# Indirect DMAs issued without a bound on their indices

**Profiler page.** The page is one execution under the profiler, slowest core; times in us unless marked ns, Lnnn a source line. Parts: engine busy times, 40 slices in busy tenths (PEclk is TensorE's granted clock), DMA queues, the critical chain, the costliest instruction groups (busy, mean ns, idle before and its releaser), DMA issues.

```text
span 662.8 us, 16691 instructions
## 1 busy us (share of the span) xinstructions
PE 422.2 (64%) x5533; PEld 307.6 (46%) x5533; DVE 338.5 (51%) x1273; ACT 250.7 (38%) x743; POOL 368.9 (56%) x578
## 2 busy tenths in 40 slices
PE   3899999999987036513999689930077743876000
PEld 3788888888875012102676567620044311333000
DVE  2568888888885037995443264411054231754232
ACT  0425445444442010001677357720067821674000
POOL 2234544544541114777760477776777777772773
PEclk9899999999997555555999779985589965999555
DMA  7113244344369759725895558779978734886332
GB/s 207 45 38 92 82 128 134 94 126 134 98 231 415 273 139 223 202 77 150 251 292 171 166 175 247 226 255 416 381 232 274 253 99 158 270 285 221 105 93 59
DMA packets 58840, 124.55 MB, mean 188 GB/s; under 512 B 12999, under 2 KB 30965, under 8 KB 56533
## 3 DMA queue, kind: packets, MB, share of 16 engines
q1 hardware_dynamic: 46325, 88.43, 42.7%
q0 software_dynamic: 10880, 22.30, 11.2%
q10 hardware_dynamic: 1568, 12.98, 4.8%
HBM read 71.74 MB, written 51.94 MB: 187 GB/s over the span
## 4 chain that ended last, share of the span: by engine, by line
POOL 18%; issue 15%; DMA 13%; PE 13%; ACT 4%; DVE 4%; SPq 1%; ACTq 1%; POOLq 1%; DVEq 0%
POOL xs L1140 9%; POOL G L1145 9%; PE PB L625 8%; DMA m<-W 5%; PE PB L607 4%; DMA G<-ys,IDX 3%; DMA zs<-ROOM 2%; ACT ROOM L746 1%; ACT XBT L738 1%; ACT X L341 1%; DMA ROOM<-xs 1%; ACTq L328 1%; ACT W L341 0%; ACT G L341 0%; DMA G<-zs,IDX 0%
## 5 line engine op out<-in xcount | busy, mean ns | idle before, releaser
L607 PE MATMUL PB<-CST,ROOM 128*96 128x128 f32 (+1 forms) x396 | 76.1, 307 | 83.4 <-issue 45.8
L625 PE MATMUL PB<-W,XBT 96*32 96x128 f32 (+1 forms) x2080 | 99.1, 323 | 35.5 <-ACT XBT L738 22.2
L607 PEld LDWEIGHTS PB<-CST,ROOM 128*96 128x96 f32 (+1 forms) x396 | 42.5, 140 | 118.7 <-issue 97.8
L1145 POOL DMA_INDIRECT G<-ys,IDX x68 | 69.1, 1016 | 47.2 <-DMA ys<-ROOM 26.8
L1140 POOL DMA_INDIRECT xs<-X,IDX x68 | 68.8, 1012 | 33.6 <-issue 32.1
L625 PEld LDWEIGHTS PB<-W,XBT 96*32 96x32 f32 (+1 forms) x2080 | 56.7, 115 | 64.2 <-ACT XBT L738 32.2
L1145 POOL DMA_INDIRECT G<-zs,IDX x68 | 68.2, 1003 | 32.3 <-issue 31.7
L1140 POOL DMA_INDIRECT xs<-HSTG,IDX x68 | 67.8, 997 | 23.2 <-issue 19.8
L746 ACT COPY ROOM<-PB 128x256 f32<-128x256 f32 (+1 forms) x132 | 56.2, 426 | 63.7 <-PE PB L625 58.0
L738 ACT COPY XBT<-PB 96x512 f32<-96x512 f32 (+1 forms) x132 | 63.2, 479 | 36.7 <-PE PB L607 34.5
L1097 POOL TENSOR_TENSOR W<-W 119x1 f32<-119x1 f32 x38 | 8.6, 226 | 96.4 <-DVE W L880 81.8
(11 more groups left out here) (162 smaller groups left out, 830.4 us busy)
## 6 DMA issues: line engine op xcount, KB each, us to landing
ROOM<-xs SPq DMA_DIRECT2D x33, 384.0 KB
zs<-ROOM SPq DMA_DIRECT2D x33, 384.0 KB
W<-rknow SPq DMA_DIRECT2D x4, 3072.0 KB, 25.7
ys<-ROOM SPq DMA_DIRECT2D x33, 256.0 KB
ROOM<-xs SPq DMA_DIRECT2D x33, 256.0 KB
W<-xt SPq DMA_DIRECT2D x19, 357.0 KB, 3.5
xs<-G ACTq DMA_DIRECT2D x1, 6528.0 KB, 21.1
W<-fknow SPq DMA_DIRECT2D x16, 384.0 KB, 4.0
```

The source lines that it names most:

```text
L607: last = tr(PB[g % 2][0:st.m, t * 128:(t + 1) * 128], XB[:, c % NX, at:at + st.m], ID)
L625: last = mm(PB[2 + n % 4][b * BS:(b + 1) * BS, g * st.n:(g + 1) * st.n], XBT[0:st.m, n % 2, col:col + BS], w[:, at:at + st.n], start=(cc = ...
L1145: pool.indirect_dma_start(out=G[:, t % 3, k, 0:cols], out_offset=None, in_=src, in_offset=bass.IndirectOffsetOnAxis(ap=IDX[:, t, q, k:k + ...
```

**Starting point.**

| | us |
|---|---|
| median of 3 runs (lowest, highest) | 666.79 (666.17, 667.36) |
| the profiled execution: its own time | 664.69 |
| the profiled execution: span of the records | 662.8 |
| GpSimd busy | 368.9 (56%) |
| TensorE matmuls busy | 422.2 (64%) |
| VectorE busy | 338.5 (51%) |
| ScalarE busy | 250.7 (38%) |
| mean granted TensorE clock | 0.807 |

**Task.**

```python
w_fk, _ = topk_sparsify(jax.nn.softmax(logits_fk, axis=-1), K)   # K = 4 of NF = 128
w_rk, _ = topk_sparsify(jax.nn.softmax(logits_rk, axis=-1), K)
all_h = jnp.einsum('bsd,ndr->bsnr', x, f_know)                   # feature_fn
h = jnp.einsum('bsnr,bsn->bsr', all_h, w_fk)
all_out = jnp.einsum('bsr,nrd->bsnd', h, r_know)                 # restore_fn
out = jnp.einsum('bsnd,bsn->bsd', all_out, w_rk)
h = h + out
```

**Modification.** Both helpers that issue indirect DMAs leave out the arguments that name the highest allowed row and say that a row above it is skipped silently. The indices come from the kernel's own slot arithmetic, which stays below the number of rows. Nothing else differs.

```diff
             def scatter(dst, t, q, src, signal):
                 for k in range(K):
                     pool.indirect_dma_start(out=dst, out_offset=bass.IndirectOffsetOnAxis(ap=IDX[:, t, q, k:k + 1], axis=0), in_=src, in_offset=None,
-                                            bounds_check=ROWS[seg(t)] - 1, oob_is_err=False).then_inc(signal, 16)
+                                            ).then_inc(signal, 16)
 
             def gather(t, q, src, cols, signal):
                 for k in range(K):
                     pool.indirect_dma_start(out=G[:, t % 3, k, 0:cols], out_offset=None, in_=src,
                                             in_offset=bass.IndirectOffsetOnAxis(ap=IDX[:, t, q, k:k + 1], axis=0),
-                                            bounds_check=ROWS[seg(t)] - 1, oob_is_err=False).then_inc(signal, 16)
+                                            ).then_inc(signal, 16)
```

**Forecast.** The prediction took GpSimd's issuing of indirect DMAs, 204 of them on the path, to bound the kernel: 666.8 us less 204 x 0.07 = 14.3 us, with about 1 us lost again, gave 653.5 us. Range 618 to 668 us.

**After the run.** The edit saved 1.2% of the run time.

The kernel without the bounds takes 659.02 us (median of 4 runs, 656.45 to 660.73) where the kernel before takes 666.79 us. The ratio is 0.988, with a 95% interval of 0.9845 to 0.9916: 5.6 to 10.3 us less. The profiled execution took 656.45 us, and its span is 654.6 us against 662.8.

A forecast was written before the change was run, and what follows sets the result against it.

The forecast's parts named there:

- Which issues count: GpSimd's indirect DMAs: 36 scatters, 136 gathers and scatters, and the last 32 gathers are on the path, 204 issues, about 266 us.
- The price of the bound: On each of the 204 issues on the path: 0.07 us less, estimated at 0.05 to 0.10, together 14.3 us.
- Where the price sits: In each GpSimd issue: the saved 0.05 to 0.10 us lies partly in the 0.30 us gap, partly in the busy time.
- One comparison per row: In each indirect DMA on GpSimd: the bound costs one immediate and a comparison per row, with no separate size for the comparison.
- The give-back: On GpSimd, where faster issue meets gathers that have not landed: about 1 us of the gain is lost again.

**Why the prediction was right in its direction and place, and too large in one term.**

The main cause of the gain is that a gather without a bound keeps GpSimd busy for 0.946 us instead of 0.998 us (medians), and a scatter for 0.960 instead of 0.973 to 0.977 us, in a kernel in which three trains of such issues, 204 in all, stand on the path to the end. Worked out with 100 gathers and 104 scatters: 100 x 0.052 + 104 x 0.014 = 6.7 us, an estimate. In the traces the three trains became 6.8 us shorter, but only 6.0 us of it is busy time (4.6 in gathers, 1.4 in scatters). The other 0.8 us is one pause in the middle train, in which GpSimd waits for VectorE: it was 1.95 to 2.90 us long in six traces, with no order by the bound. So 6.7 and 6.8 agree that closely by luck. The measured time fell by 7.8 us (5.6 to 10.3), which holds both figures.

**Which issues count: right.** The forecast took 36 scatters before the first expert stage, 136 gathers and scatters in the middle and the last 32 gathers to be on the path. In both traces the chain of waits passes through the last issue of each of these trains, and inside them GpSimd paused for more than 0.4 us only once. The three trains took 46.19, 174.03 and 39.41 us instead of 46.41, 179.52 and 40.50. The other issues brought nothing: GpSimd's wait for the first stage's stores stayed at 26.9 us (26.75 before), and the one ahead of the last gathers grew from 11.89 to 15.16 us.

**The price of the bound: wrong, the term that was mis-sized.** The forecast took 0.07 us off each of the 204 issues, an estimate that no row carried, and got 14.3 us. Measured are 0.052 us for a gather and about 0.014 for a scatter, 0.033 on average over the path, half of the estimate. Two errors stand in it. The price was too high even for a gather, and both kinds were given one price: half of the issues on the path are scatters, which pay about a quarter of what a gather pays. With the bound removed from the gathers alone the kernel took 660.91 us (ratio 0.9928, 0.9896 to 0.9961), and from the scatters alone 662.45 us (0.9954, 0.993 to 0.9979); in each, of the shortest records only those of the freed kind became shorter.

**Where the price sits: half wrong.** The forecast put part of it into the 0.30 us between two issues, for the immediate that loads the bound. That idle time is 0.30 us in every variant. With the bound kept but loaded only once for each segment, 270 immediates fewer, the time was that of the kernel before (ratio 1.0002, 0.9977 to 1.0028) and the gathers took 1.002 us (median). The immediates cost nothing that is exposed; the price of the bound is inside the busy time. The DMAs' own work is unchanged: 10880 packets and 22.30 MB on the software queue in both pages. The Trainium skill, page "Perfetto Trace Analysis", section "DMA Instruction — SWDGE (GPSIMD)", says that such a record ends when the last of two processors has written its descriptors, not when the data has moved. The traces agree that the record leaves the moving out: after the change the last gather's record lasts 0.94 us, and the chain puts 2.65 us between the same start and its landing. By that rule the time that went lies ahead of the last descriptor's writing.

**One comparison per row: half right at most.** The forecast had the bound cost one comparison for each row of a DMA, so half as much for half the rows, about 26 ns for a gather. With 64 rows in place of 128 a gather's price was 33 to 40 ns instead of 50 to 53. So a part of the price grows with the rows and a part is paid once for each DMA; one trace of each kernel does not say which is larger.

**The give-back: not shown where it was expected.** The forecast lost 1 us to gathers that had not landed. The one pause in the middle train shrank instead, from 2.78 to 1.95 us. The last expert stage, from the last scatter to the first of the last 32 gathers, took 62.5 to 63.6 us in the three traces with freed gathers and 60.0 to 62.8 us in the three with bound ones, all with 128 rows. The ranges overlap, and no run isolates a cause. Two candidates are on record. In that stage ScalarE waited 8.0 to 8.8 us for the output buffer to be stored in the first three traces, and 4.5 to 6.1 us in the others. Here are the kernel before and the kernel after (ACT is ScalarE, ROOM the buffer, zs the tensor in DRAM; us in total, times, longest):

```profile
ACT ROOM L746 <- DMA zs<-ROOM: 4.5, 3, 1.9
```

```profile
ACT ROOM L746 <- DMA zs<-ROOM: 8.8, 5, 3.7
```

Together with the waits of the same instructions for TensorE it was 15.9 to 17.5 us against 12.4 to 16.8 us, so there the ranges overlap. The other candidate is TensorE's clock: the mean granted clock in the stage, a mix of the levels 1.2 and 2.4 GHz told as a share of the higher, was 0.90 in the kernel before, which had the shortest stage, and 0.82 in the two kernels with the longest. The loss stays open.

**What the two traces alone would have suggested wrongly.** Of the 8.2 us between the spans, 3.2 lie before the first scatter. With every bound in place but in a register, the first scatter started at 253.26 us, as early as in the kernel after (253.46), and the time did not fall. One transfer of the front part makes most of the shift: it took 12.13 us in the kernel before, 9.68 us in the kernel after and 9.69 us with the bound in a register. That shift belongs to the execution that was profiled, not to the change, and together with the longer last stage it nearly cancels out of the comparison.

**What to carry to other kernels.**

When an engine issues one indirect DMA after the other, each nanosecond of an issue counts as often as issues stand on the path: count those, and price gathers and scatters apart. A bound on the indices costs a gather about 5% of its busy time here and a scatter about 1.5%; leaving it out is worth it only where the indices are safe by construction. Since most of an issue's time does not depend on its rows (0.94 us for 128 rows of a gather, 0.89 us for 64), fewer and fuller indirect DMAs might be worth more than cheaper ones; no run here shows it.

**What the runs showed of the hardware that was not expected.**

- An immediate set ahead of an indirect DMA in the same queue was free: 270 of them fewer left the 0.30 us between issues as it was, and the busy times (medians of 0.976 and 1.002 us, against 0.973 and 0.998) did not become shorter.
- The bound costs a gather, which reads by index, 50 to 52 ns, and a scatter, which writes by index, 11 to 16 ns, by the shortest records with 128 rows. No run tells why.
- Without the bound a gather (942 ns) is shorter than a scatter (956 ns) at 128 rows; with it the order is the other way round (992 against 967 ns).
- Halving the rows of an indirect DMA shortened its record by 48 to 73 ns of about 950.
- A move into a register that nothing reads vanished from the program: 16419 instructions with 272 such moves written, the same as without. The page's instruction count is worth a look before such an experiment is believed.
